# Attention front end by pairs of batches, with the last split of the attention moved between engines

### What does this kernel compute?

```python
w = cond_weight[adapter_ids]                       # one 512x512 matrix per batch
c = einsum('bsi,boi->bso', x, w)
q, k, v = c @ wq.T, c @ wk.T, c @ wv.T             # 32 query heads, 8 key/value heads, head_dim 16
q, k = rope(q), rope(k)
x = x + softmax(causal(q @ k.T / 4)) @ v @ wo.T
y = x @ W.T + b + 2.0 * (x @ A[slot]) @ Bm[slot]   # LoRA of rank 16, one slot per batch
x = x + qlinear(silu(qlinear(y, gate)) * qlinear(y, up), down)   # 512 -> 1376 -> 512
# qlinear: (q - 7.5) * scale * 0.005 weights, plus a rank 32 term * 0.02
```

### Which lines change?

The front end now works by pairs of batches (256 tokens). Two batches are conditioned into two PSUM banks, rounded, and projected with matmuls of 256 columns; two projections share one bank and are rotated by one set of VectorE operations. In half 0 the order on TensorE is batches 0, 1, 2, projections of pair 0, batch 3, projections of pair 1; in half 1 all four batches come, and are rounded, ahead of both sets of projections. The six projections of the second pair alternate with the score blocks of batch 0. The transposed values are stored pair by pair, the packing DMAs are per pair, and the first shift is issued between packings of the second pair. Nine warm-up matmuls between the stages are dropped, and those ahead of the output projection are 8, not 10. At the end of the attention VectorE normalises batch 2 and makes its low part, and all low parts of w2 come behind those of batch 3. The raw output weight has its own place, and the ring of exponentials has 11 tiles, not 12.

```diff
-PROJ_BANK = (4, 5, 6, 7, 0, 1)
+PROJ_BANK = ((4, 5, 6), (0, 1, 7))
+UNITS = PROJ // 2
 ROT = 1 + GROUPS
-S_BANK = (2, 3, 4)
-ST_BANK = (5, 6, 7)
+S_BANK = (4, 5, 2)
+ST_BANK = (3, 6, 7)
 LATE = D_CHUNKS - 3
 PARTS = ("late 0", "late 1", "early")
-ORDER = [x for b in range(NB) for x in [(part, b, r) for part in PARTS for r in range(2)] + [("max", b, 0)]]
-FIRST = 11
+ORDER = [x for b in range(NB) for x in [(part, b, r) for part in PARTS for r in range(2)] + [("max", b, 0)]
+         + [("vt", b, 0)] * (b < 2)]
+FIRST = 12
 ST_ORDER = [0, 4, 2, 6, 1, 5, 3, 7]
 ON = NB - 1 + GROUPS
+LOW = NB - 2 + GROUPS
 EVACUATE_AT = 4
 SPLIT_AT = 3
 LOW_AT = 6
-RING = 12
-WARM = (12, 2, 2, 3, 4, 10)
+RING = I_TILES
+WARM = (12, 2, 8)
...
-        places = [stage_flat[:, 0:2048], stage_flat[:, 2048:4096], raw[:, 4096:6144], raw[:, 6144:8192]]
-        adapter = [places, places[2:] + places[:2]]
+        adapter = [raw[:, 4096:6144], raw[:, 6144:8192], stage_flat[:, 0:2048], stage_flat[:, 2048:4096]]
         raw_w2 = stage_flat[:, 0:2048].rearrange("p (k n) -> p k n", k=KB)
-        raw_wo = stage_flat[:, 2048:4096].rearrange("p (k n) -> p k n", k=KB)
+        raw_wo = raw_wow[:, 1, :, :]
...
+        def pair_tokens(h):
+            return slice(2 * S * h, 2 * S * h + 2 * S)
+        def proj_out(t, h):
+            return bank[PROJ_BANK[h][t // 2]][:, 2 * S * (t % 2):2 * S * (t % 2) + 2 * S]
+        def input_out(m, h):
+            return bank[2 * h + m][:, :].rearrange("p (o n) -> p o n", o=2)
...
+                    load_adapter(0, 1)
+                    load_adapter(0, 2)
                     for k in range(KB):
                         sp.dma_start(raw_proj[:, k, :], proj_w[:, PROJ * P * k:PROJ * P * (k + 1)]).then_inc(s_rawp[k], 16)
-                if i == 0:
-                    sp.wait_ge(s_condb, 2)
-                    sp.wait_ge(s_rawp[KB - 1], 16)
-                    sp.dma_start(stage_flat[:, 2048:4096], wo_w).then_inc(s_raw[0], 16)
-                if i == 0:
+                    load_adapter(0, 3)
+                    sp.dma_start(raw_wow[:, 1, :, :].rearrange("p k n -> p (k n)"), wo_w).then_inc(s_raw[0], 16)
...
+                def pack_k(h):
+                    u, at = 2 * i + h, pair_tokens(h)
+                    sp.wait_ge(s_khi, u + 1)
+                    for c in (0, 2):
+                        sp.dma_start(packed(k4[:, :, at], c), f(khi[:, at])).then_inc(s_pack[h], 16)
+                    sp.wait_ge(s_klo, u + 1)
+                    sp.dma_start(packed(k4[:, :, at], 1), slots[:, 2, at]).then_inc(s_pack[h], 16)
+                def pack_q(h, j):
+                    u, at = 2 * i + h, pair_tokens(h)
+                    sp.wait_ge(s_qhi, u * GROUPS + j + 1)
                     for c in (0, 1):
-                        sp.dma_start(packed(q4[:, :, j, :], c), f(sq[:, j, :])).then_inc(s_pack, 16)
-                    sp.wait_ge(s_qlo, i * GROUPS + j + 1)
-                    sp.dma_start(packed(q4[:, :, j, :], 2), slots[:, R_SLOT[1 + j], :]).then_inc(s_pack, 16)
+                        sp.dma_start(packed(q4[:, :, j, at], c), f(sq[:, j, at])).then_inc(s_pack[h], 16)
+                    sp.wait_ge(s_qlo, u * GROUPS + j + 1)
+                    sp.dma_start(packed(q4[:, :, j, at], 2), slots[:, R_SLOT[1 + j], at]).then_inc(s_pack[h], 16)
...
+                pack_k(0)
+                sp.wait_ge(s_q4, 2 * i + 2)
+                for j in range(GROUPS):
+                    pack_q(0, j)
+                pack_k(1)
+                pack_q(1, 0)
                 load_shift(0)
+                for j in range(1, GROUPS):
+                    pack_q(1, j)
                 load_shift(1)
                 load_lora()
                 load_shift(2)
...
+                def input_hi(h):
+                    at = pair_tokens(h)
+                    for m in range(2):
+                        act.wait_ge(s_cond, (2 * i + h) * 2 + m + 1)
+                        nc.scalar.activation(xc[:, 0, 2 * m:2 * m + 2, at], input_out(m, h), ACT.Copy).then_inc(s_xchi, 1)
+                def k_hi(h):
+                    at = pair_tokens(h)
+                    act.wait_ge(s_krope, 2 * i + h + 1)
+                    nc.scalar.activation(khi[:, at], slots[:, 2, at], ACT.Copy).then_inc(s_khi, 1)
+                def k_masked(h, g):
+                    at = pair_tokens(h)
+                    act.wait_ge(s_khi, 2 * i + h + 1)
+                    nc.scalar.activation(sk[:, g, at], f(khi[:, at]), ACT.Copy, scale=keyrow[:, g:g + 1]).then_inc(s_km, 1)
+                def q_hi(h, j):
+                    at = pair_tokens(h)
+                    act.wait_ge(s_rope, (2 * i + h) * GROUPS + j + 1)
+                    nc.scalar.activation(sq[:, j, at], slots[:, R_SLOT[1 + j], at], ACT.Copy).then_inc(s_qhi, 1)
+                def q_pair(h, j):
+                    act.wait_ge(s_qhi, (2 * i + h) * GROUPS + j + 1)
+                    nc.scalar.activation(sp2[:, j // 2, 2 * h:2 * h + 2, :, j % 2, :].rearrange("p b h n -> p (b h) n"),
+                                         f(sq[:, j, pair_tokens(h)]).rearrange("p (b n) -> p b n", b=4),
+                                         ACT.Copy).then_inc(s_qpair, 1)
+                def rope_hi(h):
+                    k_hi(h)
+                    for g in range(4):
+                        k_masked(h, g)
+                    for j in range(GROUPS):
+                        q_hi(h, j)
+                        q_pair(h, j)
+                    act.wait_ge(s_cos, (2 * i + h + 1) * UNITS)
+                    nc.scalar.activation(slots[:, 3, pair_tokens(h)], proj_out(PROJ - 1, h), ACT.Copy).then_inc(s_vT, 1)
+                input_hi(0)
+                if i:
+                    input_hi(1)
+                if i == 0:
+                    for k in range(KB):
+                        project_hi(k)
+                rope_hi(0)
                 if i == 0:
                     resident_hi(0)
                     act.wait_ge(s_const, 16 * 4)
-                def k_hi():
-                    act.wait_ge(s_krope, i + 1)
-                    nc.scalar.activation(khi[:, :], slots[:, 2, :], ACT.Copy).then_inc(s_khi, 1)
-                def k_masked(g):
-                    act.wait_ge(s_khi, i + 1)
-                    nc.scalar.activation(sk[:, g, :], f(khi[:, :]), ACT.Copy, scale=keyrow[:, g:g + 1]).then_inc(s_km, 1)
-                def q_hi(j):
-                    act.wait_ge(s_rope, i * GROUPS + j + 1)
-                    nc.scalar.activation(sq[:, j, :], slots[:, R_SLOT[1 + j], :], ACT.Copy).then_inc(s_qhi, 1)
-                def q_pair(j):
-                    act.wait_ge(s_qhi, i * GROUPS + j + 1)
-                    nc.scalar.activation(sp2[:, j // 2, :, :, j % 2, :].rearrange("p b h n -> p (b h) n"),
-                                         f(sq[:, j, :]).rearrange("p (b n) -> p b n", b=2 * NB),
-                                         ACT.Copy).then_inc(s_qpair, 1)
-                k_hi()
-                for g in range(4):
-                    k_masked(g)
-                for j in range(GROUPS):
-                    q_hi(j)
-                    q_pair(j)
-                act.wait_ge(s_proj, i * PROJ + PROJ)
-                act.wait_ge(s_sw, i * ROT + ROT)
-                nc.scalar.activation(nrm[:, 0, :], bank[PROJ_BANK[-1]][:, :], ACT.Copy).then_inc(s_vT, 1)
+                if i == 0:
+                    input_hi(1)
+                rope_hi(1)
...
+                def rope_sum(h, j):
+                    x, v = slots[:, R_SLOT[1 + j], pair_tokens(h)], (2 * i + h) * UNITS + (1 + j) // 2
+                    pool.wait_ge(s_sw, v + 1)
+                    pool.wait_ge(s_cos, v + 1)
+                    at = 2 * S * ((1 + j) % 2)
+                    nc.gpsimd.tensor_tensor(x, x, slots[:, v % 2, at:at + 2 * S], ALU.add).then_inc(s_rope, 1)
+                def q_lo(h, j):
+                    x = slots[:, R_SLOT[1 + j], pair_tokens(h)]
+                    pool.wait_ge(s_qhi, (2 * i + h) * GROUPS + j + 1)
+                    nc.gpsimd.tensor_tensor(x.bitcast(F32R), x, f(sq[:, j, pair_tokens(h)]), ALU.subtract).then_inc(s_qlo, 1)
+                for h in range(2):
+                    at = pair_tokens(h)
+                    pool.wait_ge(s_khi, 2 * i + h + 1)
+                    nc.gpsimd.tensor_tensor(slots[:, 2, at].bitcast(F32R), slots[:, 2, at], f(khi[:, at]),
+                                            ALU.subtract).then_inc(s_klo, 1)
+                    rope_sum(h, 0)
+                    rope_sum(h, 1)
+                    q_lo(h, 0)
+                    rope_sum(h, 2)
+                    q_lo(h, 1)
+                    rope_sum(h, 3)
+                    q_lo(h, 2)
+                    q_lo(h, 3)
+                    if i == 0 and h == 0:
+                        pool.wait_ge(s_reshi, 1)
+                        nc.gpsimd.tensor_tensor(wow[:, 1, :, :], raw_wo, f(wow[:, 0, :, :]), ALU.subtract).then_inc(s_wolo, 1)
...
-                normalise(NB - 2)
```

(216 more changed lines are left out.)

127 lines of the change are left out of this document (16 added, 111 removed).

### What does the profiler show before the change?

How to read it: one execution, slowest core, us unless ns; L and a number is a source line. 1 busy time by engine, 2 the same in 40 slices (tenths; PEclk the granted TensorE clock), 3 DMA queues, 4 the chain that set the end, 5 groups by cost and what they waited for, 6 DMA issues and landing times.

```text
span 393.0 us, 5072 instructions
## 1 busy us (share of the span) xinstructions
PE 357.6 (91%) x1836; PEld 257.4 (65%) x1836; DVE 225.0 (57%) x345; ACT 162.5 (41%) x283; POOL 152.0 (39%) x154
## 2 busy tenths in 40 slices
PE   5999868888999999998999986888899999999894
PEld 1998533222888888886899853322288888888683
DVE  0057676734555489993422667574414448999433
ACT  1256425555334457662002442545411336676200
POOL 6024956679420022332033382557943001423200
PEclk9699999988999999999999999888899999999999
DMA  7952712500217333444084271233030034333002
GB/s 213 416 215 80 280 44 64 204 1 2 92 53 268 137 131 108 157 138 162 0 267 162 82 272 51 58 108 107 3 107 2 11 150 134 135 115 127 0 0 108
DMA packets 21002, 46.80 MB, mean 119 GB/s; under 512 B 2546, under 2 KB 8562, under 8 KB 19698
## 3 DMA queue, kind: packets, MB, share of 16 engines
q1 hardware_dynamic: 18386, 45.28, 32.5%
q10 hardware_dynamic: 2592, 1.20, 1.1%
HBM read 36.37 MB, written 2.10 MB: 98 GB/s over the span
## 4 chain that ended last, share of the span: by engine, by line
PE 71%; DVE 9%; POOL 7%; issue 4%; ACT 3%; DMA 3%; SPq 1%; DVEq 0%; ACTq 0%
PE bank L1192 10%; PE bank L1193 10%; PE bank L955 6%; PE bank L924 5%; PE bank L926 5%; PE bank L925 5%; PE bank L1056 4%; PE bank L1222 3%; PE bank L1223 3%; PE bank L1043 3%; PE bank L1067 3%; PE bank L1197 3%; POOL slots L614 2%; PE bank L948 2%; DMA stage<-in_cond_w_dram 2%
## 5 line engine op out<-in xcount | busy, mean ns | idle before, releaser
L1192 PE MATMUL bank<-arena,wf 128*128 128x512 f32 x176 | 68.5, 389 | 0.0
L1193 PE MATMUL bank<-arena,wf 128*128 128x512 f32 x176 | 68.5, 389 | 0.0
L682 POOL TENSOR_TENSOR xc<-slots,xc 128x512 fp32r<-128x512 f32 x8 | 11.0, 1374 | 78.7 <-ACT xc L565 78.7
L518 ACT ACTIVATE slots<-bank 128x512 f32<-128x512 f32 x48 | 26.2, 603 | 36.8 <-PE bank L1043 36.7
L758 DVE TENSOR_REDUCE mx<-bank 128x4 f32<-128x512 f32 (+1 forms) x48 | 30.5, 677 | 17.3 <-PE bank L1006 9.7
L777 DVE RECIPROCAL nrm<-bank 128x128 f32<-128x128 f32 x32 | 28.1, 916 | 20.8 <-PE bank L1067 20.8
L548 ACT ACTIVATE wf<-stage 128x512 fp32r<-128x512 int32 x32 | 19.8, 630 | 47.5 <-PE bank L1197 40.3
L657 POOL TENSOR_SCALAR_AFFINE_SELECT slots<-slots 128x512 f32<-128x512 f32 x48 | 29.3, 634 | 25.2 <-ACT slots L518 25.1
L1193 PEld LDWEIGHTS bank<-arena,wf 128*128 128x128 f32 x176 | 33.0, 188 | 6.9
L1192 PEld LDWEIGHTS bank<-arena,wf 128*128 128x128 f32 x176 | 33.0, 188 | 6.8
L881 DVE SCALAR_TENSOR_TENSOR slots<-slots 128x512 f32<-128x512 f32 x22 | 34.6, 1573 | 0.8
(11 more groups left out here) (149 smaller groups left out, 796.0 us busy)
## 6 DMA issues: line engine op xcount, KB each, us to landing
stage<-in_gu_q_dram SPq DMA_DIRECT2D x22, 512.0 KB, 3.8
stage<-in_dn_q_dram SPq DMA_DIRECT2D x10, 512.0 KB, 3.3
raw<-in_cond_w_dram SPq DMA_DIRECT2D x4, 1024.0 KB, 8.7
arena<-arena SPq DMA_DIRECT2D x16, 256.0 KB, 2.5
stage<-in_cond_w_dram SPq DMA_DIRECT2D x3, 1024.0 KB, 8.5
arena<-slots SPq DMA_DIRECT2D x8, 256.0 KB, 2.4
stage<-in_c_w_dram SPq DMA_DIRECT2D x2, 1024.0 KB, 4.9
out_dram<-slots SPq DMA_DIRECT2D x8, 256.0 KB, 5.8
```

The lines of the kernel that those rows point to most:

```text
L682: nc.gpsimd.tensor_tensor(hid(n, 1), slots[:, U_SLOT[n % 4], :], f(hid(n, 0)), ALU.subtract).then_inc(s_hlo, 1)
L1192: mm(ps[w][:, :], wt[:, w, k, :], xb[:, 0, k, :], start=(k == 0), stop=False)
L1193: mm(ps[w][:, :], wt[:, w, k, :], xb[:, 1, k, :], start=False, stop=(k == KB - 1))
```

### What were the times without the change?

| quantity | before |
|---|---|
| median of 3 runs | 393.96 us (391.42 to 395.15) |
| profiled execution: time, span | 394.77 us, 393.0 us |
| granted TensorE clock, mean | 0.959 |
| PE busy | 357.6 us (91%) |
| DVE, ACT, POOL busy | 225.0, 162.5, 152.0 us |
| DMA | 46.80 MB, mean 119 GB/s |
| chain that ended last | PE 71%, DVE 9%, POOL 7%, issue 4%, ACT 3%, DMA 3% |

### What was expected?

The prediction took TensorE to bound the front end, with one exposed latency before the first turned scores. Its gains, 1.7 + 0 + 2 x 2.0 = 5.7 us, took 393.96 us to 388.3 us, range 382 to 394.

### Did it help?

Run time went up by 2.3%.

The changed kernel took 402.56 us (median of 4 runs, 401.00 to 406.69), the kernel before 394.55 us in the runs beside it (median of 4). The ratio is 1.0226, with a 95% interval of 1.0119 to 1.0332: slower, by something between 1.2% and 3.3%, where 388.3 us was forecast.

What follows compares the result with a forecast made beforehand.

Steps and rivals of the forecast that it cites:

- Half 0: forecast 0: Front end of half 0, up to its attention: overlap expected to be given back in waits, 0 us.
- the waits from the fourth batch: Half 0: fourth batch stands between both sets of projections, its rounding queued behind pair 0's rotary work; overlap lost, 0 us.
- Half 1: forecast -1.7 us: Half 1, conditioning to attention: pair 0's rotation runs under pair 1's projections, taking 1.7 us off 9.9 us.
- 9.9 us: Half 1, conditioning to attention: score blocks, warm-ups and waits, beside 14.52 us of conditioning and 16.6 us of projections in 41.0 us.
- Cost of a 256-column matmul: Projections: estimated 0.115 us each, so 144 cost the same 16.6 us and splitting adds almost no TensorE work.
- The rival of 0.14 us: Projections: 256-column matmuls bound by weight load add 3.6 us per half; with one more microsecond of waits each, about 396 us.
- End of the attention: forecast -2.0 us in each half: Attention's end: w2's low parts moved behind, eight warm-ups; output projection begins at 94.5 instead of about 96.5, 2.0 us per half.

### Why was the prediction wrong?

**The main cause.** By pairs, the front end leaves TensorE idle in half 0 where it had been busy, and what follows the idle stretches runs at the low clock. The attention of half 0 started at 62.12 us instead of 53.87 us, 8.25 us later, more than the whole difference of the spans (6.9 us). Two interventions show it for about half of the loss. With warm-up matmuls that compute nothing in three idle stretches of half 0 and one of half 1, the clock from 44 to 49 us went from 0.66 to 1.00 and the kernel took 398.1 us instead of 402.6 us. The kernel before had nine warm-ups between these stages that the change dropped, four of them ahead of the turned scores; to put back only these was not tried. With the DMA of the first batch's maxima (the shift) and ScalarE's copy of pair 1's values moved ahead of other work of pair 1, it took 399.2 us; each of the two starts of the attention had waited 3.0 us for them. The two gains don't add up: both together, with the rounding of the output weight moved ahead of pair 0's rotary work, came to 398.3 us.

**Half 0: forecast 0, measured +8.25 us.** This is the step that failed. The forecast took it that the time won by overlap would go into waits of equal size, and set this term to 0. The projections did start early, at 25.01 us instead of 27.16 us. But TensorE waited 2.4 us ahead of them and 0.28 us before each of the next three blocks for the weights' low parts; it conditioned the fourth batch and then waited 2.8 us for its low part, as ScalarE first finished pair 0's rotary work and a rounding of 1.9 us of the output weight; it waited 1.5 us for maxima; and it waited 3.0 us ahead of the turned scores. These are 10.6 us, where the kernel before waited 3.1 us. After the three longest waits the granted clock fell to 0.50 (28 to 30 us, 46 to 48 us, 62 to 64 us), which is the 1.2 GHz level: the projections of 256 columns then came every 0.21 us and not every 0.12 us. In the kernel before the clock was 1.00 from 20 us up to the attention. The sum had no term for this. The Trainium skill says in TensorE: Matmul & The Clock Gate, under "What's actually happening", that the throttled clock is the default and activity lifts it; the trace agrees, with 1.00 from 44 to 49 us where the idle stretch ahead was filled.

**Order of the batches.** The forecast expected the waits from the fourth batch, which stands between the two sets of projections in half 0. Moving it doesn't help: with that batch ahead of both the kernel took 402.9 us. Its wait of 2.8 us went, but 2.2 us for its adapter's DMA came, and the wait for maxima grew from 1.5 to 3.7 us, behind a sum on VectorE that took 2.55 instead of 0.43 us beside an instruction of GpSimd.

**Half 1: forecast -1.7 us, measured +1.4 us.** The 1.7 us were a share of 9.9 us that no row gave. It was said that the rotation of pair 0 would hide under the projections of pair 1, and that the attention would still wait for pair 1's last value. The second part decided: in pair 1's own chain the second set of rotations came behind the maxima of batch 0 in the order of TensorE and VectorE, then four query groups alternated between GpSimd and ScalarE at 1.4 us each, and only then ScalarE copied the values (ended 249.67 us). With that copy and the shift ahead, and three warm-ups, the stretch was 39.8 us in the trace, against 41.1 us before. So a gain of about 1.3 us was in reach, and the order inside pair 1 turned it around.

**Cost of a 256-column matmul.** Estimated at 0.115 us, measured 0.12 us at the full clock (starts at 222.44, 222.56 and 222.68 us), so 144 of them take 17.3 us and not 16.6 us, 0.7 us more per half. The rival of 0.14 us did not happen. Its sum was wrong as well: 393.96 + 2 x 3.6 + 2 x 1 - 4.0 is 399.2 us, or 397.5 us with the 1.7 us kept, and not 396 us.

**End of the attention: forecast -2.0 us in each half, by itself nothing that can be told from none.** The low parts of w2 did stand ahead: from GpSimd's last selection to the output projection the changed kernel takes 3.6 us in each half, where the kernel before took 6.3 and 6.2 us. But put into the kernel before, this part alone gave 393.8 us against 393.6 us (ratio 0.9973, interval 0.9933 to 1.0013). The price of the move was left out. VectorE's low part took 1.52 us beside GpSimd's, where a product of the same size took 0.72 us, the last two selections took 1.67 instead of 1.22 us, TensorE waited 1.4 and 0.9 us for them, and the later low parts of w2 cost 0.7 to 0.9 us in the second conditioning of half 0. That these prices eat up the whole gain is not shown: the attention of half 0 also ran at a granted clock of 0.77 in that trace, against 0.88 before.

**What stays open.** With the waits ahead of the attention shortened, 4.7 us remained (398.3 against 393.6 us). In the trace of that kernel half 0's attention starts 2.8 us later than before (56.67 against 53.87 us), still behind waits of 1.6 us for the low part of pair 1's input and 1.5 us for maxima, and the attentions take 45.2 and 44.3 us against 42.7 and 43.8 us. For the rest the queue of SyncE is the suspect: it has 30 packing DMAs per half instead of 15, at 0.6 us of issue each, and the shifts of the next batches stand behind them. When one shift was moved ahead, its wait of 2.3 us went and one of 3.4 us came before the next batch, and the time stayed at 398.1 us. How much the queue costs by itself was not measured, nor what the doubled number of instructions on ScalarE and GpSimd costs.

### What carries over to other kernels?

Cutting a stage in two pays only where the second part's last result, not the first part's, stops being what the next stage waits for: follow that result through every engine's order and every queue before counting an overlap. Each of the three new handovers that left TensorE idle for 2 to 3 us in half 0 cost the wait and 2 us or more of matmuls at half the clock behind it; where the handover can't be removed, it can be filled with matmuls that compute nothing, which was worth 4.5 us here. Moving work between VectorE and GpSimd at a place where both are active must be priced with both running.

### What was not expected of the hardware?

- A sum on VectorE with both inputs in SBUF (128x256, 0.43 us) took 2.55 us beside a GpSimd subtraction of 4.56 us, and ended 0.27 us after it; VectorE's products that read PSUM (128x512) kept their 0.69 us beside the same one. The Trainium skill, SBUF — State Buffer, "Who interferes with whom", states: "A DVE instruction with two SBUF inputs contends with a GpSimd instruction that reads SBUF". The trace agrees.
- The same shows at the attention's end: 1.52 us for a VectorE subtraction of 128x512 beside GpSimd's of the same size. The other engine can be the one that is slowed: VectorE's product of that size kept its 0.72 us there, and the pair of GpSimd selections beside it took 1.68 us instead of 1.22 us.
- A packing DMA of half the size kept its issue time of about 0.6 us in the queue and landed in 2.1 us instead of 2.5 us, so halving the transfers doubled their cost to the queue.
